# Hand-overs around the broadcast product and the merged stage, and the rounding pass of the second weight on ScalarE

### Which function is being tuned?

```python
xn = layernorm(x)
# attention with 64 landmarks, 16 heads of 64
s1 = softmax(q @ k_l.T);  s2 = softmax(q_l @ k_l.T);  s3 = softmax(q_l @ k.T)
attn = (s1 @ (pinv(s2) @ (s3 @ v))) @ Wo + bo
# feed forward, hidden 4096, both products on quantised operands
h = act_quant(xn) @ ternary(w1).T
h = silu(depthwise_conv3(h))
ffn = act_quant(h) @ ternary(w2).T      # the scale is 127 / max|h| of the token
out = x + attn + ffn
# ternary(w) = clip(round(w / mean|w|), -1, 1) * mean|w|
```

### Which lines change?

1. The seam loads (`sp_seam`) and the first `xq` and `inv` loads are issued ahead of the load of w1. The zeroing of the seam and the row maxima and exponentials of the second sequence's block 0 move into the loop over g's evictions.
2. The rounding pass of w2 in the merged stage is a ScalarE activation in place of a GpSimd `tensor_scalar`; ScalarE now makes both passes.
3. Attention blocks 10 to 15 of the second sequence get own store buffers and changing PSUM banks (`LATE`), so that a copy does not wait for the store before it. Block 15 runs after the broadcast matmul of group 0, and is copied out among the casts. The ternary pass of piece 15, the silu and the absolute values of the last chunks stand in another order. w2 is loaded again in four parts with a semaphore each.
4. From group 1 on, the last 8 steps of the second product of the group before stand between the transposes and the broadcast matmul, and the first two hidden chunks of the group after stand behind the broadcast matmul.

```diff
+N_SUBT = 8
+LATE = 10
+LATE_BANK = {10: (3, 4), 11: (0, 1), 12: (3, 4), 13: (0, 1), 14: (2, 3), 15: (6, 3)}
...
         sp.wait_ge(S["inv_st"], 32)
+        self.sp_seam(sp)
+        for i in range(2):
+            sp.wait_ge(S["xq_st%d" % i], 16 * NB)
+        sp.wait_ge(S["o_ps"], NSEQ * NPAIR)
+        self.sp_xq(sp, 0)
+        self.sp_invbc(sp, 0)
         sp.wait_ge(S["zt_ps"], 2)
         sp.wait_ge(S["a1_ps"], 4 * NPAIR)
...  (load of w1)
-        self.sp_xq(sp, 0)
-        self.sp_invbc(sp, 0)
-        self.sp_seam(sp)
...
@@ pe_ffn
-                for n in range(N_SUBH, N_SUB):
+                for n in range(N_SUBH, N_SUB - N_SUBT):
                     self.pe_sub(pe, gt - 1, *sub_of(n))
...
             ins.then_inc(S["m_tp"], 1)
             if gt == 0:
-                self.pe_attn(pe, 1, NB - 1)
-            elif gt + 1 < NG:
-                self.pe_hidden(pe, gt + 1, 0)
-                self.pe_hidden(pe, gt + 1, 1)
+                pe.wait_ge(S["at_ev"], 2 * (NB + 13))
+                pe.wait_ge(S["h_seam"], NHP)
+                self.pe_hidden(pe, 1, 0)
+                self.pe_hidden(pe, 1, 1)
+            else:
+                for n in range(N_SUB - N_SUBT, N_SUB):
+                    self.pe_sub(pe, gt - 1, *sub_of(n))
             pe.wait_ge(S["m_dg"], gt + 1)
             pe.matmul(pb[7], self.ones, self.macc, start=True, stop=True
                       ).then_inc(S["m_bc"], 1)
             if gt == 0:
-                pe.wait_ge(S["at_ev"], 2 * NSEQ * NB)
-                pe.wait_ge(S["h_seam"], NHP)
-                self.pe_hidden(pe, 1, 0)
-                self.pe_hidden(pe, 1, 1)
+                self.pe_attn(pe, 1, NB - 1)
+                for grp in (0, 1):
+                    for hc in range(NHC // 4):
+                        self.pe_sub(pe, 0, grp, hc)
+            elif gt + 1 < NG:
+                self.pe_hidden(pe, gt + 1, 0)
+                self.pe_hidden(pe, gt + 1, 1)
...
@@ act_tern
-            ac.wait_ge(S["wt_gp"], k - NPC + 1)
+            st = self.stg[k % 2]
+            ac.wait_ge(S["wt_ld%d" % (k % 2)], 16 * (k // 2 + 1))
+            ac.activation(st, st, AF.Identity, bias=self.crnd,
+                          scale=self.recw[:, 1:2]).then_inc(S["wt_rn"], 1)
+            ac.wait_ge(S["wt_rn"], k - NPC + 1)
             ac.activation(t8, st2, AF.Sign, bias=self.crnd_neg, saturate=False
                           ).then_inc(S["wt_ac"], 1)
...
@@ act_merged, behind the loop
+        self.act_s1t(ac, 1, NB - 1)
+        self.act_centre(ac, 0, NHP - 1)
+        self.act_late(ac, 10)
+        self.act_silu0(ac, 4)
         for j in (0, 1):
...  (silu of the last pair)
-        self.act_attn(ac, 1, late + 1)
+        self.act_abs0(ac, 9)
+        self.act_tern(ac, 2 * NPC - 1)
+        self.act_abs0(ac, 10)
+        self.act_late(ac, 11)
+        self.act_abs0(ac, 11)
+        self.act_abs0(ac, 12)
+        self.act_late(ac, 12)
         self.act_abs0(ac, 13)
         self.act_abs0(ac, 14)
...  (absolute value of the last pair)
-        for j in range(late + 2, NB):
-            self.act_attn(ac, 1, j)
+        self.act_late(ac, 13)
+        self.act_late(ac, 14)
```

More of the change, by code:

```diff
@@ L53 @@
 ABS0_AT = {6: (0, 1), 7: (2,), 8: (3,), 9: (4,), 11: (5,), 12: (6,), 13: (7,),
-           14: (8,), 15: (9, 10)}
+           14: (8,)}
+LATE = 10
+LATE_BANK = {10: (3, 4), 11: (0, 1), 12: (3, 4), 13: (0, 1), 14: (2, 3),
+             15: (6, 3)}
+LATE_ST = {10: ("at_sh0", 11), 11: ("at_sh1", 11), 12: ("at_st0", 9),
+           13: ("at_st1", 9), 14: ("at_l14", 1), 15: ("at_l15", 1)}
 A1_STEPS = [(6, 2), (6, 3), (7, 0), (7, 1), (7, 2)]
@@ L227, in on_chip @@
         self.sc2 = [c(184, 4), c(188, 4)]
+        self.crnd = c(192)
         self.xnT = hx[:, 0:8192].bitcast(BF16)
@@ L251, in on_chip @@
         self.at1 = [wr[:, 2048 + i * 512:2560 + i * 512] for i in (0, 1)]
+        self.at_late = {10: wr[:, 2048:3072], 11: rs[:, 6152:7176],
+                        12: ag[:, 1024:2048], 13: ag[:, 2048:3072],
+                        14: ag[:, 3072:4096], 15: rs[:, 6152:7176]}
         self.xlb = rs[:, 0:256].bitcast(BF16)
@@ L314, in semaphores @@
         l_ps l_nm l_exp l_sm l_tp l_cp a_ps at_ev at_st0
-        at_st1 at_sh0 at_sh1
-        wa_ld0 wa_ld1 wa_abs tot_ps wsc wt_ld0 wt_ld1 wt_dv wt_gp wt_ac wt_st0 wt_st1
-        w1_ld w2_ld0 w2_ld1 xq_ld iv_ld h_ps sm_ps h_ev h_seam h_edge h_a1 h_a3
+        at_st1 at_sh0 at_sh1 at_l14 at_l15
+        wa_ld0 wa_ld1 wa_abs tot_ps wsc wt_ld0 wt_ld1 wt_dv wt_rn wt_ac wt_st0 wt_st1
+        w1_ld w2_ld0 w2_ld1 w2_ld2 w2_ld3 xq_ld iv_ld h_ps sm_ps h_ev h_seam h_edge h_a1 h_a3
         h_t1 h_si h_sb h_ab h_mx m_fin m_tp m_dg m_bc q_ti q_cv yg yl ev_a ev_b r_x r_b
@@ L394, in sp_program @@
                          ).then_inc(S["w1_ld"], 16)
-        for i in range(2):
-            sp.wait_ge(S["xq_st%d" % i], 16 * NB)
-        sp.wait_ge(S["inv_st"], 32)
-        self.sp_xq(sp, 0)
-        self.sp_invbc(sp, 0)
-        self.sp_seam(sp)
-        for k in range(NPC):
+        for k in range(NPC - 1):
             self.sp_tern_store(sp, NPC + k)
@@ L408, in sp_program @@
         self.sp_xq(sp, 1)
[L409 to L415, removed]
-        self.sp_invbc(sp, 1)
[L417 to L421, removed]
-        sp.wait_ge(S["m_fin"], 1)
[L423 to L427, removed]
+        self.sp_at_late(sp, 10)
+        self.sp_invbc(sp, 1)
+        sp.wait_ge(S["wt_st0"], 16 * (N_SP1 + NPC) // 2)
+        self.sp_w2(sp, 0)
+        self.sp_tern_store(sp, 2 * NPC - 1)
+        self.sp_at_late(sp, 11)
+        sp.wait_ge(S["wt_st1"], 16 * (N_SP1 + NPC) // 2)
+        self.sp_w2(sp, 1)
+        self.sp_at_late(sp, 12)
+        self.sp_at_late(sp, 13)
+        sp.wait_ge(S["m_fin"], 1)
+        self.sp_w2(sp, 2)
+        self.sp_at_late(sp, 14)
+        self.late_stored(sp, 10)
+        sp.wait_ge(S["a_ps"], 2 * (NB + 12))
+        self.sp_w2(sp, 3)
+        self.sp_at_late(sp, 15)
         for t in range(2, NG):
@@ L564, in sp_at_half, with sp_at_late, late_stored, sp_w2 @@
                      in_=self.at1[h]).then_inc(S["at_sh%d" % h], 16)
+    def sp_at_late(self, sp, i):
+        S = self.S
+        sp.wait_ge(S["at_ev"], 2 * (NB + i) + 2)
+        sp.dma_start(out=self.out_d[1, i * 128:i * 128 + 128, :],
+                     in_=self.at_late[i]).then_inc(S[LATE_ST[i][0]], 16)
+    def late_stored(self, eng, i):
+        name, n = LATE_ST[i]
+        eng.wait_ge(self.S[name], 16 * n)
+    def sp_w2(self, sp, q):
+        dst = self.w2hi if q // 2 else self.w2lo
+        c = slice(q % 2 * 4096, q % 2 * 4096 + 4096)
+        sp.dma_start(out=dst.bitcast(BF16)[:, c],
+                     in_=self.w2_sp[:, q * 4096:(q + 1) * 4096]
+                     ).then_inc(self.S["w2_ld%d" % q], 16)
     def sp_at_wait(self, sp):
@@ L964, in pe_attn @@
         pe.wait_ge(S["l_cp"], g + 1)
+        banks = LATE_BANK[i] if s and i >= LATE else (3, 4)
         for h in range(2):
-            if g:
+            if s and i > LATE:
+                self.pe_late_bank(pe, i, h)
+            elif g:
                 pe.wait_ge(S["at_ev"], 2 * (g - 1) + h + 1)
@@ L969, in pe_attn @@
                 ins = pe.matmul(
-                    self.pb[3 + h],
+                    self.pb[banks[h]],
                     self.s1t_of(s, i)[:, pr * 128:(pr + 1) * 128],
@@ L974, in pe_attn, with pe_late_bank @@
             ins.then_inc(S["a_ps"], 1)
+    def pe_late_bank(self, pe, i, h):
+        S = self.S
+        if i == 11:
+            pe.wait_ge(S["l_exp"], 2 * NSEQ * NB)
+        elif i == 14 and h == 0:
+            pe.wait_ge(S["l_cp"], NSEQ * NB)
+        elif i == 14:
+            pe.wait_ge(S["at_ev"], 2 * (NB + 12) + 1)
+        elif i == 15 and h == 0:
+            pe.wait_ge(S["h_ev"], NHP)
+        elif i == 15:
+            pe.wait_ge(S["at_ev"], 2 * (NB + 14) + 2)
+        else:
+            pe.wait_ge(S["at_ev"], 2 * (NB + i - 2) + h + 1)
     def s1t_of(self, s, i):
@@ L1095, in pe_ffn @@
             if gt == 0:
-                pe.wait_ge(S["at_ev"], 2 * NSEQ * NB)
-                pe.wait_ge(S["h_seam"], NHP)
-                self.pe_hidden(pe, 1, 0)
-                self.pe_hidden(pe, 1, 1)
-            for hc in range(Q_HC if gt + 1 < NG else NHC):
+                self.pe_attn(pe, 1, NB - 1)
[5 more added lines that the diff above has]
+                self.pe_hidden(pe, gt + 1, 1)
+            for hc in range(0 if gt else NHC // 4, Q_HC if gt + 1 < NG else NHC):
                 self.pe_sub(pe, gt, 0, hc)
@@ L1116, in pe_hidden @@
             pe.wait_ge(S["h_ev"], gt * NHP + p - 1)
+        if gt == 1 and hc == 2:
+            pe.wait_ge(S["at_ev"], 2 * NSEQ * NB)
         if gt and hc == 3:
@@ L1144, in pe_sub @@
             elif grp == 0:
-                pe.wait_ge(S["l_exp"], 2 * NSEQ * NB)
-                pe.wait_ge(S["w2_ld0"], 32)
+                pe.wait_ge(S["at_ev"], 2 * (NB + 14))
             else:
@@ L1149, in pe_sub @@
```

(55 more changed lines are left out.)

### What does the profiler show before the change?

The page is one execution under the profiler, slowest core; times in us unless marked ns, Lnnn a source line. Parts: engine busy times, 40 slices in busy tenths (PEclk is TensorE's granted clock), DMA queues, the critical chain, the costliest instruction groups (busy, mean ns, idle before and its releaser), DMA issues.

```text
span 1737.6 us, 30402 instructions; the slowest of 8 cores (1726.2 to 1737.6 us)
## 1 busy us (share of the span) xinstructions
PE 1569.9 (90%) x9900; PEld 780.5 (45%) x9900; DVE 1311.0 (75%) x1927; ACT 1134.6 (65%) x1636; POOL 259.6 (15%) x274
## 2 busy tenths in 40 slices
PE   4888987999878879997799999999999999999988
PEld 2555553444445544443344444444444444444433
DVE  6865557888655668787579789798797896987970
ACT  4765555777554656777467677686776776867761
POOL 4622401112103201111001110011001100110001
PEclk9999998999999999999899999999999999999999
DMA  9954655898545454444699724555347256453524
GB/s 256 276 154 135 164 154 189 231 264 235 134 133 177 157 153 152 145 136 135 176 110 121 106 25 85 69 64 83 43 61 104 26 80 72 60 86 44 61 25 49
DMA packets 68682, 214.13 MB, mean 123 GB/s; under 512 B 7696, under 2 KB 14256, under 8 KB 62384
## 3 DMA queue, kind: packets, MB, share of 16 engines
q1 hardware_dynamic: 46512, 153.46, 29.1%
q0 software_dynamic: 22016, 58.73, 27.8%
HBM read 168.11 MB, written 86.00 MB: 146 GB/s over the span
## 4 chain that ended last, share of the span: by engine, by line
PE 74%; DVE 10%; issue 6%; DMA 5%; ACT 4%; SPq 1%; DVEq 0%; POOL 0%; ACTq 0%; POOLq 0%
PE pp L1131 25%; PE pp L1121 23%; PE pp L879 5%; PE pp L969 5%; PE pp L940 4%; PE pp L674 4%; PE pp L799 1%; DMA wr<-Wv 1%; DVE rs L1580 1%; DVE rs L1759 1%; DMA out<-wr 1%; PE pp L796 1%; DMA invseam<-inv_sp 1%; DVE cell L1576 1%; PE pp L805 1%
## 5 line engine op out<-in xcount | busy, mean ns | idle before, releaser
L1131 PE MATMUL pp<-wr,ag 128*128 128x512 fp8e4 x2048 | 486.6, 384 | 19.3 <-ACT ag L2082 19.3
L1121 PE MATMUL pp<-rs,wr 128*128 128x512 bf16 x2048 | 483.8, 380 | 4.5 <-DVE keep L1690 3.8
L1131 PEld LDWEIGHTS pp<-wr,ag 128*128 128x128 bf16 x2048 | 201.9, 99 | 272.3 <-issue 37.6
L1121 PEld LDWEIGHTS pp<-rs,wr 128*128 128x128 fp8e4 x2048 | 200.2, 98 | 247.6 <-issue 10.1
L2145 ACT ACTIVATE rs<-rs,cb_sb,cw_sb 128x512 f32<-128x512 f32 x256 | 194.5, 807 | 109.1 <-DVE rs L1683 108.4
L1683 DVE TENSOR_TENSOR rs<-pp,rs 128x1024 f32<-128x1024 f32 x128 | 156.4, 1222 | 80.5 <-PE pp L1121 77.8
L1641 DVE SCALAR_TENSOR_TENSOR rs<-rs,cw_sb 128x512 f32<-128x512 f32 x256 | 180.0, 744 | 0.3
L2111 ACT ACTIVATE hx<-rs 128x512 f32<-128x512 f32 x224 | 139.3, 628 | 47.7 <-DVE rs L1654 44.5
L2237 POOL DMA_DIRECT2D out<-rs x64 | 55.7, 1003 | 756.8 <-ACT rs L2099 730.1
L2082 ACT CAST ag<-rs 128x1024 bf16<-128x1024 int16 x128 | 133.8, 1045 | 45.0 <-DVE rs L1759 35.0
L1654 DVE SCALAR_TENSOR_TENSOR rs<-rs,cw_sb 128x512 f32<-128x512 f32 x224 | 157.7, 745 | 0.0
(11 more groups left out here) (192 smaller groups left out, 1903.5 us busy)
## 6 DMA issues: line engine op xcount, KB each, us to landing
wr<-w1T SPq DMA_DIRECT2D x32, 1024.0 KB, 6.4
wr<-w2T SPq DMA_DIRECT2D x32, 1024.0 KB, 6.6
rs<-x SPq DMA_DIRECT2D x32, 512.0 KB, 7.1
out<-x POOLq DMA_DIRECT2D x8, 2048.0 KB, 26.2
out<-bo POOLq DMA_DIRECT2D x8, 2048.0 KB, 26.7
out<-rs POOLq DMA_DIRECT2D x64, 256.0 KB, 6.1
xq_sp<-rs SPq DMA_DIRECT2D x32, 256.0 KB, 7.0
out<-rs SPq DMA_DIRECT2D x16, 512.0 KB, 4.0
```

The lines of the kernel that those rows point to most:

```text
L1121: ins = pe.matmul(self.pb[bank], self.w1f[:, kc * DH + hc * 128: kc * DH + hc * 128 + 128], xq[:, kc], start=(kc == 0), stop=(kc == KC - 1))
L1131: return pe.matmul(self.pb[bank], self.h2q[:, hc * TT + tb * 128:hc * TT + tb * 128 + 128], self.w2_of(hc, half), start=(hc == 0), stop=(h ...
```

### How long did it take before?

| what | before |
|---|---|
| time, median of 3 runs (range) | 1741.04 us (1739.3 to 1742.93) |
| profiled execution: its time / span of the slowest core | 1739.14 / 1737.6 us |
| TensorE matmul busy | 1569.9 us (90%) |
| VectorE / ScalarE / GpSimd busy | 1311.0 / 1134.6 / 259.6 us |
| 660 to 820 us: TensorE / VectorE / ScalarE busy, of 160 us | 144.9 / 133.8 / 115.6 us |
| TensorE idle ahead of L1131, ended by the cast on ScalarE (L2082) | 19.3 us in all, longest 2.7 |
| TensorE idle ahead of L969, ended by the copy of L1980 on ScalarE, 560 to 900 us | 16.6 us in 2 waits, longest 9.3 |
| granted TensorE clock, 820 to 840 / 840 to 860 us | 0.73 / 0.84 |

### What happened to the run time?

New time over old: 1.0221, so slower.

The changed kernel takes 1782.88 us against 1741.99 us, a ratio of 1.0221 with a 95% interval of 1.0184 to 1.0257: about 39 us slower, where 18 us less were forecast. In some executions the cores of one half of the chip show a lower granted clock and the time is some per cent longer; the ratios, and the times of all kernels from here on, leave these out.

A forecast was written before the change was run, and what follows sets the result against it. The prediction took TensorE (90% busy) to bound the kernel, idle at hand-overs where the change acts. It summed 7 + 13 + 3 - 5 = 18 us less, to 1723 us, range 1711 to 1735.

The forecast's parts named there:

- The entry to the merged stage: Start of the merged stage: with seam loaded early only w1's load remains, first hidden chunk near 637 us; 7 us less.
- The end of the stage: End of the merged stage: own store buffers leave the maximum as the limit, known near 841 us; 13 us less.
- The later hand-overs: Between groups: moved work covers TensorE's cast waits, but most waiting only moves to the maximum; 3 us less.
- The rounding pass: Merged stage: ScalarE gains about 2 us in each of 16 steps, mostly hidden; VectorE freed from GpSimd; 5 us more.
- The strongest way to the other side: Merged stage: all 16 passes on the path add 32 us, over the 23 us gained: 1750 us; slower given 0.06.

### Why was the prediction wrong?

**The main cause was not in the prediction.** It priced what the change adds and takes on the engines, and counted for GpSimd only that VectorE loses no time to it any more. The step that failed was to leave at nothing what the moved passes held back: behind them in GpSimd's program stand the accumulating transfers of x and of the bias, 2048 KB each. In the kernel before they were issued from 861.91 us on, held back by the rounding passes and by a wait for all attention stores; with both gone they were issued at 622 and 648 us, beside the loads of xq, w1 and the inverse scales that the merged stage waits for. The first hidden chunk (the entry to the merged stage) came 53.5 us after the last product of the third softmax with v, not 18.1 us, in the mean of the cores: 35.4 us of a loss of about 39. Three runs show it. With nothing added to the changed kernel but a wait of GpSimd, ahead of the transfers, for the stores of attention blocks 10 to 15, it took 1745.2 us beside 1749.2 us for the kernel before, and the entry 19.5 us. With the three transfers moved early in the kernel before, and nothing else, that kernel took 1794.5 and 1815.0 us in two executions, against 1747.5 us. With a wait that let them go at 844 us the entry was mended (22.7 us), but they met the stores of blocks 12 to 14, whose buffers the first group's casts now write, and the kernel took 1778.9 us.

The Trainium skill, "DMA: Bandwidth & Descriptors", section "Issuing engines are not separate DMA queues", says that transfers issued by different engines run on the same 16 DMA engines and interleave. The trace agrees: from 627 to 684 us the queue of GpSimd's transfers took 63.7% of the 16 engines' time and the queue of the loads 31.1%.

**The entry to the merged stage: 7 us less were forecast.** The step was that with the four seam loads early only the load of w1 would remain, so that the first hidden chunk could start near 637 us. Even without the collision it fails. With the transfers held back until the stores of blocks 10 to 15 had landed, the entry took 19.5 us, 1.4 us more than before, and TensorE waited 8.0 us for w1. In all four runs that had this order of the loads and kept the transfers out of this stretch the entry took 19.5 to 22.7 us, never less than the 18.1 us of before. The trace of the kernel with that wait, core 2, shows what stands there now (windows: stretch, length, busy time of TensorE, its weight loads, VectorE, ScalarE and GpSimd, granted clock, DMA share, GB/s; then the timeline):

```profile
632.00:634.00 2.00, 2.00 (x11) 0.90 (x10) 1.76 (x3) 0.42 (x2) 0.00 (x0) 1.00 0.25 14
634.00:636.00 2.00, 2.00 (x11) 0.94 (x10) 1.41 (x3) 2.00 (x3) 0.00 (x0) 1.00 0.25 18
...
648.62 3.52 PE L1174 MATMUL pp<-rs,wr 128*128 128x512 bf16 x8 [7.99 <-DMA wr<-w_sp]
```

Before, the DMA engines were 93% busy from 623 to 641 us, and the seam came last: its packets of under 512 B moved from 640 to 646 us, when the first hidden chunk could already run. Now the seam is first, and for 4 us, 632 to 636 us, the engines move 14 and 18 GB/s at a quarter of their time (the view of the transfers counts 1680 packets of under 512 B from 623 to 648 us), though xq and the inverse scales have been issued and w1 is being issued behind it. That the seam's packets hold the rest back is the likely reading; no run moved the seam loads alone. The 8 us of waiting also lower the clock: the granted clock was 0.50 from 646 to 648 us (1.2 of 2.4 GHz), and the first hidden chunk took 3.52 us, not the 1.89 us of before. VectorE's wait of 6.33 us for the seam is gone from the traces, but VectorE waits 9.1 us for the first hidden chunk in its place, and the merged loop with the pass on GpSimd was 170.6 us, as before (169.8 us). In that kernel the fourth hidden chunk started 13.1 us behind the first, in the mean of the cores, and 13.7 us before the change: by then 0.6 us was left of the gain.

**The end of the stage: 13 us less were forecast for the profiled core.** This stretch, from the last transposes of the first softmax to the first group's, was 40.7 us before, so about 28 us were meant, and all cores of the changed kernel show 28.6 to 28.9 us. The mechanism was right: with own store buffers the wait of 9.3 us behind the stores is gone, TensorE waits 5.3 us for a copy on ScalarE in its place, and with the pass back on GpSimd the transposes wait 2.5 us for the maximum. The size was in part luck. The forecast counted one rounding pass of ScalarE here (2 us); two lie on the way, and both cost their time. The mean of the cores fell by 9.3 us, since the other cores had lost less to begin with; the forecast had taken its 13 us from the core that lost most.

**The later hand-overs: 3 us less were forecast, 4.2 us were measured** from the first to the last group's transposes, and 3.3 us in the kernel with GpSimd's added wait; this stretch also holds the first group's hand-over, which the change rebuilt. The rows are the waits of TensorE in the changed kernel, from 900 us on, and show what the forecast said, that the wait changes its place:

```profile
PE pp L1128 <- DVE rs L1786: 15.5, 7, 2.2
PE pp L1184 <- ACT ag L2160: 3.5, 2, 2.7
```

The transposes (L1128) now wait for the maximum (L1786), seven times, 15.5 us in all; the waits for the cast were 19.3 us and are 3.5 us. From 900 us on TensorE's waits were 21.2 us before (18.6 us for the casts and 2.6 us in the last group) and are 19.0 us: 2.2 us less.

**The rounding pass: 5 us were forecast, it costs 14.4 us.** This is the mis-sized term. ScalarE was busy 115.6 of 160 us, and the forecast let most of the pass vanish in the idle rest, except in the three steps with grouped silus, and set VectorE's freedom from GpSimd against it. With the transfers held back in both, moving the pass back to GpSimd shortened the merged loop, from the first hidden chunk to the last transposes of the first softmax, by 10.0 us and the end of the stage by 4.4 us, of 33.4 us of passes (of the 4.4 us, 2 were in the forecast's sum for the end of the stage). The kernel took 1731.2 us in place of 1745.2 us. In the first 63 us of the loop the pass cost nothing; the 10.0 us are lost behind that, spread over the steps and not only in the three with grouped silus, about 1 us of the 2.09 us in each. ScalarE's idle time was real, but it lies ahead of exponentials that VectorE and TensorE wait for in turn, and an order fixed by the program puts the pass in front of the next of them. Behind the last exponential ScalarE has next to no idle time (0.8 to 1.3 of 34.6 us), and the two passes there cost all they take.

**What was left of the gains.** With the pass on GpSimd and the transfers held back, what remains is the new order and the new buffers, for which 7 + 13 + 3 = 23 us were forecast. The cores of this kernel are 13.7 us shorter in the mean (1719.7 against 1733.4 us). The end of the stage gave 13.7 us (24.3 against 38.0) and the groups 4.8 us (808.7 against 813.5); the entry was 1.7 us and the loop 0.8 us longer.

**The strongest way to the other side** was named as all 16 passes lying on the path, 1750 us. The kernel was slower for another reason, and slower than that.

### What carries over to other kernels?

A pass that an engine executes also delays whatever stands behind it in that engine's program. Before work or a wait is taken off an engine, read on to its next DMA issue, look up when it went out before and what it would meet if it went at once; then give it a wait of its own for the event that it should follow. In a stage whose idle time is spread over a chain of three engines, do not count an engine's idle share as room: ScalarE was idle 28% of the time, and the 14 passes in the loop (29 us) still cost 10 us, the two behind it their full time.

### What did the runs show of the hardware?

- An accumulating transfer from HBM to HBM took about twice the DMA time per byte of the loads beside it. From 627 to 684 us queue 0 took 63.7% of the engines' time for 4.35 MB and queue 1 took 31.1% for 4.46 MB: 14.6 against 7.0 per cent of the stretch per MB. No run has a plain transfer from HBM to HBM, so how much of this is the adding stays open.
- When the DMA engines are full, even the issue is slow. The same four seam loads of 1.5 KB kept the queue's sequencer 2.12 us in the run in which they went first and the transfers were away, 8.59 us in the kernel before, where they stand behind w1, xq and the inverse scales, 16.00 us in the changed one and 40.27 us in the kernel before with early transfers; all that stands behind them in program order waits too. The same section of the Trainium skill's "DMA: Bandwidth & Descriptors" calls the time to initiate a DMA usually small beside the DMA itself. For one load the trace agrees: in the changed kernel 16.00 us for four are 4.0 us each, beside 20.5 us from issue to landing in the median. But four in a row held the queue for the 16.00 us, and with it the load of w1.
